# A one-core transformer with dense products moved between three stretches of its attention loop

**Profile.** The page is one execution under the profiler, slowest core; times in us unless marked ns, Lnnn a source line. Parts: engine busy times, 40 slices in busy tenths (PEclk is TensorE's granted clock), DMA queues, the critical chain, the costliest instruction groups (busy, mean ns, idle before and its releaser), DMA issues.

```text
span 3628.4 us, 161866 instructions
## 1 busy us (share of the span) xinstructions
PE 3057.8 (84%) x67516; PEld 2011.5 (55%) x67516; DVE 2606.6 (72%) x9159; ACT 1679.1 (46%) x1969; POOL 1335.2 (37%) x2047
## 2 busy tenths in 40 slices
PE   4798888889889888888888888888988988975699
PEld 1656655655555565565565665565565566553233
DVE  3877777786786787786787777778678778754544
ACT  3445454454454464554454545445445445435222
POOL 3424434533533532542542443353353354230000
PEclk8899999998999999999899999999889999987899
DMA  2101101110100100110110110110010010020000
GB/s 78 27 18 39 29 18 38 37 30 18 39 28 19 40 27 19 38 30 17 38 29 17 39 35 13 36 38 29 18 39 28 19 40 29 18 77 12 3 9 12
DMA packets 91118, 105.93 MB, mean 29 GB/s; under 512 B 64880, under 2 KB 68208, under 8 KB 90400
## 3 DMA queue, kind: packets, MB, share of 16 engines
q1 hardware_dynamic: 86944, 82.95, 8.2%
q10 hardware_dynamic: 3456, 12.58, 0.9%
HBM read 53.53 MB, written 29.36 MB: 23 GB/s over the span
## 4 chain that ended last, share of the span: by engine, by line
PE 63%; DVE 16%; issue 11%; ACT 9%; DMA 1%; SPq 0%; DVEq 0%; ACTq 0%
PE acc L648 23%; PE ring L606 15%; PE acc L557 5%; DVE red L1026 5%; PE ring L574 4%; ACT score L847 3%; PE acc L563 3%; DVE score L1075 2%; PE acc L738 2%; PE ring L727 2%; PE ring L728 2%; DVE q_t L1026 1%; PE red L668 1%; DVE res L928 1%; PE ring L622 1%
## 5 line engine op out<-in xcount | busy, mean ns | idle before, releaser
L648 PE MATMUL acc<-score,diag 32*32 32x128 f32 (+6 forms) x37440 | 939.4, 254 | 199.3 <-issue 167.9
L648 PEld LDWEIGHTS acc<-score,diag 32*32 32x32 f32 x37440 | 817.0, 137 | 348.3 <-issue 313.6
L606 PE MATMUL ring<-k_t,diag 32*32 32x64 f32 (+5 forms) x26688 | 900.1, 288 | 117.4 <-ACT score L847 63.6
L1026 DVE TENSOR_TENSOR red<-red,score 128x32 f32<-128x32 f32 (+5 forms) x2520 | 759.8, 301 | 265.1 <-ACT score L847 204.1
L1264 POOL TENSOR_TENSOR q_t<-q_t,score 128x64 f32<-128x64 f32 (+4 forms) x1728 | 860.5, 498 | 135.5 <-POOL q_t L1264 0.2
L606 PEld LDWEIGHTS ring<-k_t,diag 32*32 32x32 f32 x26688 | 630.1, 136 | 452.3 <-issue 391.5
L847 ACT ACTIVATE score<-ring 128x1024 f32<-128x1024 f32 (+3 forms) x456 | 419.7, 937 | 564.3 <-PE ring L606 564.3
L1075 DVE TENSOR_TENSOR score<-red,score 128x64 f32<-128x64 f32 (+6 forms) x3312 | 655.0, 273 | 0.8
L865 ACT ACTIVATE score<-score 128x1024 f32<-128x1024 f32 (+3 forms) x456 | 420.1, 967 | 93.2 <-DVE score L1075 92.6
L1239 POOL TENSOR_TENSOR n_t<-n_t 128x512 f32<-128x512 f32 x240 | 293.9, 1224 | 455.9 <-DMA v_scratch<-n_t 438.9
L1093 DVE TENSOR_TENSOR red<-red,score 128x64 f32<-128x64 f32 (+5 forms) x1536 | 387.3, 252 | 57.0 <-ACT score L865 1.8
(11 more groups left out here) (186 smaller groups left out, 2674.8 us busy)
## 6 DMA issues: line engine op xcount, KB each, us to landing
wb_s<-in_wb SPq DMA_DIRECT2D x24, 581.0 KB, 5.6
h_in<-h_scratch SPq DMA_DIRECT2D x24, 512.0 KB, 5.5
diag<-gl SPq DMA_DIRECT2D x768, 16.0 KB
v_scratch<-n_t SPq DMA_DIRECT2D x24, 512.0 KB, 4.4
diag<-v_scratch SPq DMA_DIRECT2D x768, 16.0 KB
h_scratch<-att ACTq DMA_DIRECT2D x24, 512.0 KB, 6.2
wa_s<-in_wa SPq DMA_DIRECT2D x24, 193.5 KB, 5.8
score<-in_x_t SPq DMA_DIRECT2D x8, 512.0 KB, 6.1
```

What stands on the lines that cost most here:

```text
L606: last = mm(view_block(dst[p, c:c + n], rs), diag[p, KEYS_AT[jh], p, jr], view_queries(k_t[p, :], rs), start=True, stop=True)
L648: last = mm(view_queries(acc[p, :], rs), diag[p, VALS_AT[jh], p, jr], view_block(score[p, col + off:col + off + n], rs), start=(j == 0), s ...
L1026: V.tensor_tensor(r, r, s, ALU.max).then_inc(s_max, 1)
```

**Starting point.**

| | before |
|---|---|
| median of 3 runs | 3648.43 us |
| the profiled execution: its time, its span | 3630.26 us, 3628.4 us |
| TensorE busy, share of the span | 3057.8 us, 84% |
| VectorE | 2606.6 us, 72% |
| ScalarE | 1679.1 us, 46% |
| GpSimd | 1335.2 us, 37% |
| mean granted TensorE clock | 0.919 |
| chain that ended last: TensorE, VectorE, issue, ScalarE | 63%, 16%, 11%, 9% |
| first score product of two passes in a row | 1512.15 and 1643.70 us |

**Reference program.**

```python
smask = (i[:, None] & i[None, :]) == 0           # 1024 x 1024
scores = einsum('bhqd,bhkd->bhqk', q, k) * scale
scores = scores * smask                          # masked scores are 0, not -inf
a = softmax(scores, axis=-1)
att = einsum('bhqk,bhkd->bhqd', a, v) @ wo + bo
h = _ln(h + att, g1, be1)
ff = gelu(h @ w1 + b1, approximate=False) @ w2 + b2      # 128 -> 512 -> 128
h = _ln(h + ff, g2, be2)
```

**Modification.** The dense steps get other slots, and a new set of slots stands among the value products. The denominator's product, its reciprocal and the normalisation of attention move from the end of a pass to the start of the next. Key and value tiles hold only the diagonal 32x32 blocks, so that keys, queries and values have buffers of their own and a pass takes 16 key and 16 value transfers in place of 32 and 32. The residual is loaded by DMA in place of a ScalarE copy; the third set of transposes goes. TensorE's loop over passes is written out.

```diff
-        diag = sb("diag", [128, 3, 128, BLOCKS // 2])
+        big = sb("big", [128, 24 * SEQ])
+        kd = big[:, 0:4 * SEQ].rearrange("p (m j) -> p m j", j=BLOCKS)
+        vd = big[:, 4 * SEQ:8 * SEQ].rearrange("p (m j) -> p m j", j=BLOCKS)
+        keys, vt, ct, qry = (big[:, (8 + i) * SEQ:(9 + i) * SEQ] for i in range(4))
...
-        SPREAD_AFTER = 0
-        PE_SLOT = {1: ["project0"], 3: ["mean0"], 5: ["var0"], 9: ["up00"], 11: ["up01"], 12: ["down0"], 13: ["up10"],
-                   14: ["up11"]}
-        DVE_SLOT = {1: ["add_att"], 3: ["centre0"], 5: ["norm0"], 12: ["add_ffn0"]}
-        ACT_SLOT = {3: ["square0"], 5: ["log0", "rstd0"], 6: ["affine0"], 9: ["gelu00"], 11: ["gelu01"],
-                    13: ["gelu10"], 14: ["gelu11"]}
+        DEN_AFTER, SPREAD_AFTER = 0, 2
+        REC_AFTER, NORM_ATT_AFTER = 0, 2
+        PE_SLOT = {4: ["project0"], 6: ["mean0"], 8: ["var0"]}
+        DVE_SLOT = {4: ["add_att"], 6: ["centre0"], 8: ["norm0"]}
+        ACT_SLOT = {6: ["square0"], 8: ["log0", "rstd0"], 9: ["affine0"]}
         MASK_AFTER = 13
-        RSTD_AFTER, NORM_AFTER, AFFINE_AFTER, RES_AFTER = 5, 7, 7, 8
-        K_AFTER, QV_AFTER, KEV_AFTER = 8, 14, 12
+        PE_EXP_SLOT = {1: ["up10"], 3: ["up11"], 5: ["down1"], 7: ["mean2"], 9: ["var2"]}
+        ACT_EXP_SLOT = {3: ["gelu10"], 6: ["gelu11"], 11: ["square2"], 13: ["log2", "rstd2"], 16: ["affine2"]}
+        DVE_EXP_SLOT = {1: ["add_ffn0"], 8: ["add_ffn1"], 11: ["centre2"], 15: ["norm2"]}
+        ETOK_AFTER, KEV_AFTER = 2, 17
+        K_AFTER, Q_AFTER, V_AFTER = 12, 14, 16
+        UP_BANKS = (acc, red)
+        DOWN_BANKS = (ring[:, 1, 0:HALF], ring[:, 1, HALF:UNIT])
...
@@ TensorE, among the scores @@
                     if with_tail:
+                        if u == DEN_AFTER:
+                            den_by_token(it - 1)
                         if u == SPREAD_AFTER:
                             spread(it - 1)
                         for step in PE_SLOT.get(u, ()):
                             tail(it - 1, step)
@@ TensorE, at the row maxima @@
+                pe.wait_ge(s_free, ONE + it * SUNITS + SUNITS)
                 if with_tail:
-                    tail(it - 1, "down1")
-                pe.wait_ge(s_free, ONE + it * SUNITS + SUNITS)
+                    tail(it - 1, "up00")
...
                 last.then_inc(s_rtr, 1)
                 if with_tail:
-                    tail(it - 1, "mean2")
+                    tail(it - 1, "up01")
...
                 last.then_inc(s_mb, 1)
-                for cols in TILE_COLS:
-                    last = nc.tensor.transpose(ring[:, 0, cols], q_t[:, cols], ident[:])
-                last.then_inc(s_mbe, 1)
                 if with_tail:
-                    tail(it - 1, "var2")
+                    tail(it - 1, "down0")
@@ TensorE, among the value products @@
+                    if with_tail:
+                        for step in PE_EXP_SLOT.get(u, ()):
+                            tail(it - 1, step)
...
-            with pe.Fori(1, ITERS - 1) as it:
+            for it in range(1, ITERS - 1):
                 iteration(it)
@@ ScalarE, copying scores out @@
+                    if with_tail and LOW_READ[u]:
+                        act.wait_ge(s_den, (it - 1) * len(LOWP) + LOW_READ[u])
+                    if with_tail and HIGH_READ[u]:
+                        act.wait_ge(s_dend, (it - 1) * (len(HIGHP) + 1) + HIGH_READ[u])
                     act.wait_ge(s_full, ONE + it * SUNITS + u + 1)
@@ VectorE, at the row maxima @@
-                V.tensor_scalar(m_tok[:, 0:HEADS], m_tok[:, 0:HEADS], floor[:], None, ALU.max).then_inc(s_m, 1)
-                V.tensor_scalar(m_tok[:, HEADS:], m_tok[:, HEADS:], 0.0, None, ALU.max).then_inc(s_m, 1)
...
-                V.tensor_copy(lanes, m_tok[:].unsqueeze(2).broadcast_to([128, BLOCKS, LO])).then_inc(s_m, 1)
...
-                if with_tail:
-                    tail(it - 1, "centre2")
+                V.tensor_tensor(lanes, spread_lanes(m_tok), spread_lanes(floor), ALU.max).then_inc(s_m, 1)
...
@@ VectorE, shifting the scores @@
-                        if with_tail and u == NORM_AFTER:
-                            tail(it - 1, "norm2")
...
+                        if with_tail:
+                            for step in DVE_EXP_SLOT.get(u, ()):
+                                tail(it - 1, step)
```

More of the change, by code:

```diff
@@ L212, in adaln_kernel @@
         sel = sb("sel", [128, HEADS])
-        floor = sb("floor", [128, 1])
+        floor = sb("floor", [128, BLOCKS])
         m_tok = sb("m_tok", [128, BLOCKS])
@@ L295, in adaln_kernel @@
         s_vst = sem("v_stored")
[L296 to L299, removed]
+        s_kx = sem("diag_keys_loaded")
+        s_vx = sem("diag_values_loaded")
         s_max = sem("max_steps")
@@ L393, in adaln_kernel @@
         HIGHP = [p for p in MAXP if p[1] >= GAP[1]]
-        SPREAD_AFTER = 0
-        PE_SLOT = {1: ["project0"], 3: ["mean0"], 5: ["var0"], 9: ["up00"], 11: ["up01"], 12: ["down0"], 13: ["up10"],
-                   14: ["up11"]}
-        DVE_SLOT = {1: ["add_att"], 3: ["centre0"], 5: ["norm0"], 12: ["add_ffn0"]}
-        ACT_SLOT = {3: ["square0"], 5: ["log0", "rstd0"], 6: ["affine0"], 9: ["gelu00"], 11: ["gelu01"],
-                    13: ["gelu10"], 14: ["gelu11"]}
-        MASK_AFTER = 13
-        RSTD_AFTER, NORM_AFTER, AFFINE_AFTER, RES_AFTER = 5, 7, 7, 8
-        K_AFTER, QV_AFTER, KEV_AFTER = 8, 14, 12
+        LOW_READ, HIGH_READ = ([sum(q <= u for q, *_ in part) if any(q == u for q, *_ in part) else 0
+                                for u in range(SUNITS)] for part in (LOWP, HIGHP))
+        DEN_AFTER, SPREAD_AFTER = 0, 2
[3 more added lines that the diff above has]
+        ACT_SLOT = {6: ["square0"], 8: ["log0", "rstd0"], 9: ["affine0"]}
+        MASK_AFTER = 13
+        PE_EXP_SLOT = {1: ["up10"], 3: ["up11"], 5: ["down1"], 7: ["mean2"], 9: ["var2"]}
[3 more added lines that the diff above has]
+        K_AFTER, Q_AFTER, V_AFTER = 12, 14, 16
         NORM_BANKS = {0: acc, 2: ring[:, 1, :]}
+        UP_BANKS = (acc, red)
+        DOWN_BANKS = (ring[:, 1, 0:HALF], ring[:, 1, HALF:UNIT])
         WIDE_BANKS = (ring[:, 0, :], ring[:, 1, :], acc[:], red[:])
@@ L438, in _ @@
             sp.wait_ge(s_hst, ONE + 16 * BATCH)
[L439 to L476, removed]
@@ new lines, in load_input, with load_tail @@
+            def load_input(i, ahead=0):
+                it = i + ahead
+                sp.wait_ge(s_hst, ONE + it * 16 + 16)
+                sp.sem_inc(s_past, 1)
+                sp.dma_start(wa_s[:], wa[ahead:][bass.ds(i, 1)].rearrange("a p n -> p (a n)")).then_inc(s_wa, 16)
+                sp.dma_start(h_in[:], h_dram[ahead:][bass.ds(i, 1)].rearrange("a p n -> p (a n)")).then_inc(s_h, 16)
+            def load_tail(it):
+                sp.wait_ge(s_lnorm, it * ITER_LN + PRE_LN)
+                sp.sem_inc(s_past, 1)
+                sp.dma_start(res[:], h_dram[bass.ds(it, 1)].rearrange("a p n -> p (a n)")).then_inc(s_res, 16)
+                sp.wait_ge(s_lout, ONE + it * ITER_LN + PRE_LN)
+                sp.sem_inc(s_past, 1)
+                sp.dma_start(wb_s[:], wb[bass.ds(it, 1)].rearrange("a p n -> p (a n)")).then_inc(s_wb, 16)
@@ new lines, in load_attention @@
+            def load_attention(it):
+                sp.wait_ge(s_vev, ONE + it + 1)
+                sp.sem_inc(s_past, 1)
+                sp.dma_start(v_dram, vt).then_inc(s_vst, 16)
+                sp.wait_ge(s_kev, it + 1)
+                sp.sem_inc(s_past, 1)
+                sp.wait_ge(s_full, ONE + it * SUNITS)
+                for h in range(HEADS):
+                    p = slice(h * HD, (h + 1) * HD)
+                    sp.dma_start(kd[p, h % 4 * LO:(h % 4 + 1) * LO, :],
+                                 keys[p].rearrange("p (l j) -> p l j", l=LO)).then_inc(s_kx, 16)
+                sp.wait_ge(s_pv, ONE + it)
+                sp.sem_inc(s_past, 1)
+                sp.wait_ge(s_vst, it * 16 + 16)
+                for h in range(HEADS):
+                    sp.dma_start(vd[h * LO:(h + 1) * LO, h % 4 * HD:(h % 4 + 1) * HD, :],
+                                 v_dram[h * HD:(h + 1) * HD, :].rearrange("d (l j) -> l d j", l=LO))\
+                        .then_inc(s_vx, 16)
@@ L478, in _ @@
+            load_input(0)
+            sp.wait_ge(s_zero, 2)
+            load_attention(0)
+            with sp.Fori(0, ITERS - 1) as it:
+                sp.wait_ge(s_qev, it + 1)
+                load_input(it, ahead=1)
+                load_tail(it)
+                sp.wait_ge(s_vx, it * 256 + 256)
+                sp.sem_inc(s_past, 1)
+                load_attention(it + 1)
+            load_tail(ITERS - 1)
             sp.wait_ge(s_fin, ONE + 2 * ITERS - 1)
@@ L578, in spread, with den_by_token @@
             def spread(i):
-                pe.wait_ge(s_rec, i * 3 + 3)
+                pe.wait_ge(s_rec, i * REC_STEPS + REC_STEPS)
                 for cols in TILE_COLS:
```

(166 more changed lines are left out.)

84 lines of the change are left out of this document (34 added, 50 removed).

**Effect.** Change in run time: +2.6%.

The changed kernel takes 3742.34 us (median of four runs, 3734.65 to 3751.55) against 3648.6 us before (four runs, one more than in the table above): a ratio of 1.0258, with a 95% interval of 1.0222 to 1.0294. It is slower, by about 94 us.

What follows compares the result with a forecast made beforehand. TensorE bounds the scores, then VectorE would. Per pass 6 + 1 - 3.5, or 3.5 us saved, about 83 us over 24 passes with the ends unchanged: 3565 us, between 3470 and 3660; faster 0.72.

Steps and rivals of the forecast that it cites:

- The scores: Score stretch of a pass: 15.3 us of TensorE work leaves, VectorE becomes the limit, so about 6 us shorter, not 15.
- VectorE was to become the limit: Among the scores: VectorE replaces TensorE as limit and takes over reciprocals and normalisation of attention, an estimated 3 us.
- The row maxima: 12.4 us stretch: centring (1.28 us) leaves, first FFN half runs in TensorE's idle 4.5 us; 1 us less.
- The value products, with the boundary: Value stretch: 11 to 12 us more TensorE work, against restart, denominator's product and gaps; grows by about 3.5 us.
- the 2 us credited to the loop's restart: Between passes: the two microseconds in which the loop starts again go with the written-out loop.
- Half of some 9 us of gaps: Value stretch: long dense products give TensorE's instruction supply time to catch up; half of some 9 us credited.
- The strongest way to the other side: Among shifts: VectorE waits for FFN's second half, holding exponentials; 7 us more a pass, about 3730 us; slower overall 0.17.

**Why the prediction was wrong.**

The main cause of the slowdown is the order of the DMA-issuing queue. The change puts the store of the values, which waits for the last projection of a pass, ahead of the 16 key transfers that the next pass's first score product needs. TensorE then stands idle for 14.9 us ahead of each of 23 passes, where it stood for about 2 us before. With the keys put back ahead of the store, and nothing else touched, the changed kernel took 3475.89 us against 3628.97 us for the kernel before, a ratio of 0.9587 where the change as made gives 1.0258. With the order of the change put into the kernel before alone, that kernel went up by 297 us (3925.92 us, one run).

Point by point, for one pass, as the two traces show it, with the mean over 20 passes before and 22 after behind it:

- **The scores, forecast 6 us shorter, were 10.3 us shorter** (65.70 to 55.44 us), 8.3 us in the mean, half of the passes at a granted clock of 0.96 to 0.98 and half at 0.85 to 0.88. The direction held and the size was too small. VectorE was to become the limit with 3 us more to do there; its busy time in fact fell, from 45.75 to 44.54 us, while TensorE's fell by 12.0 us, from 59.14 to 47.13 us, and neither engine fills the stretch.
- **The row maxima, forecast 1 us shorter, were 0.9 us shorter** (9.37 to 8.48 us; 1.1 us in the mean).
- **The value products, with the boundary, were forecast 3.5 us longer and came out 14.1 us longer**: 1.1 us in the products (54.55 to 55.65 us) and 13.0 us in the boundary (1.93 to 14.90 us); in the mean 1.2 and 12.75 us. The products went better than forecast: without the 2 us credited to the loop's restart the forecast for them was about 5.5 us more. Half of some 9 us of gaps was credited; TensorE's idle time among them was 7.9 us and fell to 1.5 us, and its busy time rose by 7.5 us at a granted clock of 1.00, where it had been 0.94.
- **The failed step is the boundary, where the sum had "the two microseconds between passes in which the loop starts again, which go with the written-out loop".** The sum took the loop's restart for the only thing at the boundary. It put the wait for the keys at nothing and never followed the queue that brings them, though the whole change moves the store of the values ahead of them (lines that the quoted diff does not show) and in the trace before 16 key transfers took 11.64 us to issue. Forecast 2 us shorter, the boundary came out 13.0 us longer.

The three parts make this pass 2.9 us longer (14.1 less 10.3 and 0.9), where 3.5 us shorter was forecast. Over all passes the mean rose by 4.55 us, from 132.39 to 136.94 us. Of that the boundary is about +12.8 us (14.9 less 2.2 us in the mean) and the rest of the pass about -8.2 us. So the moves of dense work did what they were to do, and were paid for elsewhere. With both the order of the queue and the loop as they were before, the rest of the change took 3560.33 us, 2.2% less than the kernel before (1.7 to 2.8%).

The strongest way to the other side was named as VectorE waiting for the FFN's second half among the shifts. That wait is there: VectorE waited 211.8 us in all for the down products, 8.23 us of it at one place in the traced pass. It cost TensorE next to nothing: it was busy for 54.14 of the 55.65 us of that stretch, and of its 50.0 us of idle time ahead of value products in the whole run all but 0.8 us is put down to issue and not to the exponentials; with the loop restored, where the profile names more of the releasers, the exponentials have 7.3 of 34.7 us. The outcome has the sign and almost the time of that sentence (3730 us), for another reason: that it came near is luck.

The loop: with the loop restored in the changed kernel the time was 3716.27 us, no different from the change as made, since the restart hides in the longer wait. With the keys ahead of the values the restored loop costs 84 us (3560.33 against 3475.89 us). The forecast of about 2 us a pass was right for the kernel before (1.83 to 2.44 us between passes inside the loop, none where it is entered or left), and could show only once the keys came in time. What it missed was the lower clock behind the restart: over 22 passes the scores took 62.2 us at a granted clock of 0.86 with the loop restored, and 56.9 us at 0.93 without.

**What to carry to other kernels.**

A DMA queue runs in the order of its program, so a transfer inherits every wait that stands ahead of it: when a change reorders a queue, write down for each transfer what it now waits behind and when its consumer starts, as for any compute engine. When a pass is made shorter, price what must be ready at its boundary with the rows of the issuing queue too, and not only those of the engine that limits. A gap that the profile puts down to "issue" can still be a wait for data; the same gap in a variant, or the start times of the queue's rows, tells which.

**What the runs showed of the hardware.**

- The issuing queue's time went by the number of transfers, not by their bytes. A key transfer took 0.625 us (median) on the queue both before, at 16 KB, and after, at 32 KB; a value transfer 0.306 us in both. So half as many transfers of twice the size take half the queue's time. The keys come from SBUF and the values from DRAM; whether that makes the factor of two was not tried. The Trainium skill, "Perfetto Trace Analysis", section "DMA Instruction — HWDGE (DVE, Sync)", says that the time shown for such an instruction covers the making of descriptors and not the movement of the data. The trace agrees: TensorE started 2.0 us after the last key transfer's row had ended.
- TensorE's gaps among small products became fewer when long products stood between them. Among the value products the idle time put down to issue came to 167.9 us in the kernel before and to 49.2 us after the dense products had been spread there. In the traced pass before, four of the six gaps among small products (0.25, 0.43, 0.87 and 4.17 us) fall behind rows of 127 or 128 products. That TensorE waits there for its instructions fits both, but no run changed that alone.
- The granted clock behind a gap did not go by the gap's length. In the changed kernel the second pass and the 21 behind it all follow a gap of 14.9 us and all start low (0.50 to 0.62 over the first 3.5 us). Over the next 9.5 us the clock was 0.96 to 1.00 in 11 of them and 0.52 to 0.58 in the other 11. In the last pass, too, behind 14.88 us, it stayed low, and the first 16-column products took 3.59 us in place of 1.96 us:

```profile
1564.80 1.96 PE L603 MATMUL acc<-sel,q_t 128*128 128x16 f32 x16
...
3207.50 3.64 PE L623 MATMUL ring<-big 32*32 32x512 f32 x16 [14.88 <-issue]
3211.07 3.59 PE L603 MATMUL acc<-sel,q_t 128*128 128x16 f32 x16
```

  With the loop restored and the keys first, after 4.30 us, five products and another 1.45 us of idle time, the next 12.67 us ran at 0.50. Why is left open.
